# 31 warm-up matmuls instead of 26, and the first counts' weights moved to VectorE: one change to a recommendation kernel on eight cores

## The chip, the cores and the metric

The kernel runs on all 8 cores of one Trainium2 chip, each with 128 of the 1024 batch rows. The metric is the device time in microseconds (us) of the slowest core. Engines are named as the profile names them: PE is TensorE (PEld its weight loads), DVE is VectorE, ACT is ScalarE, POOL is GpSimd, SP is SyncE, which issues the loads from memory.

## The reference

```
mask    = sequence_ids != 0                                  # (1024, 200)
seq_emb = where(mask, item_embeddings[clip(sequence_ids-1, 0)], 0)
pooled  = seq_emb.sum(1) / max(mask.sum(1), 1)
user    = pooled @ W_rec.T + b_rec
retr    = item_embeddings[retrieved_indices].mean(1)         # 50 ids each
gate    = sigmoid(concat(user, retr) @ gate_W.T + gate_b)
logits  = (gate*user + (1-gate)*retr) @ proj_W.T + proj_b    # 12500 items, hidden 512
```

All data are float32.

## The kernel before, in words

No embedding row is gathered. Each core counts how often each of its 128 batch rows names each of the 12,500 items, once for the history and once for the retrieved ids, and then multiplies the counts with the whole embedding table.

**Counting.** The item number is split into a low part (0 to 127) and a high part (0 to 97). For batch rows in groups of 24, 24, 24, 24, 16, 8, 4 and 4, DVE compares the low parts with a ramp (`compare_lo`, L494), the high parts likewise (`compare_hi`, L484), and turns the low comparison into one-hot bytes (`lo_onehots`, L510). ACT turns the high comparison into one-hot bytes for the first four groups (`hi_onehots`, L329), DVE for the last four (L503). PE multiplies low with high one-hots, two matmuls for each batch row (`make_tables`, L624), into tables of up to 8 batch rows; there are 17 tables and three PSUM slots for them. ACT takes each table to the tile `counts` (`take_table`, L320). A count is one 16-bit word: its low byte counts the history, its high byte the retrieved ids.

PE runs matmuls on a tile of ones that nobody reads (`keep_busy`, L657; "fillers" below): `WARM_UP` = 26 of them ahead of the first group, 4 after each of the first three groups, and 5 after the last group. They write the PSUM bank of the history sum, which the first real matmul starts anew.

**Summing.** The embedding table comes in 49 units of 256 items by 512 values, 512 KB each, loaded by SP into 16 buffers. ACT copies a unit to a rounded high part (`split_high`, L343), DVE subtracts it from the raw values to get the low part (`split_low`, L523); the parts have 4 slots. The counts of the unit become float weights: the history half on DVE (`hist_weight`, L517), the retrieved half on ACT (`retr_weight`, L335). PE then runs 4 matmuls on the history sum and 4 on the retrieved sum (`sum_unit`, L638). Unit 0 is split during the counting (`EARLY_SPLITS` = 1): its high part by ACT after the first group's tables, its low part by DVE after the last comparison.

The order of each engine is written out by hand. After the last table, before the change:

```
ACT:  wait table_taken; retr_weight(0); split_high(1); retr_weight(1); split_high(2); ...
DVE:  wait table_taken; hist_weight(0) (waits for split_high(0));
      hist_weight(1), then split_low(1), each waiting for split_high(1); ...
PE:   unit u: wait low_ready u+1, hist_weight_ready u+1; 4 matmuls;
      wait retr_weight_ready u+1; 4 matmuls
```

SP's load of a unit waits until the low part of the unit that had its buffer before is done.

**After the sums** come the small products for user, gate and mix, and then the projection: 25 blocks of up to 512 items, whose weights are loaded, split and multiplied in the same way (L733 to L735), taken by ACT (L367) and stored by DMAs that ACT issues (L374).

Of the kernel before, what the change touches and what calls it, by code (L numbers as in the profile page):

```python
# [47 lines left out]
TABLE_SLOTS = 3  # L48


WARM_UP, BETWEEN, KEEP_BUSY = 26, {0: 4, 1: 4, 2: 4}, 5
NCOL = 512
NBLK = -(-ITEMS // NCOL)
LAST_COLS = ITEMS - (NBLK - 1) * NCOL
# [12 lines left out]
RAW, EXTRA, PARTS = 16, 8, 4  # L67
# [8 lines left out]
EARLY_SPLITS, SPLIT_AT = 1, 1  # L76
# [55 lines left out]
def build(nc, ids, emb, w_rec, b_rec, w_gate, b_gate, w_proj, b_proj, out):  # L132
    bias_dram = nc.dram_tensor("bias_dram", (3, ITEMS), BF16, kind="Internal").ap()
    with ExitStack() as ctx:
        def sb(name, shape, dt, stack=ctx):
            return stack.enter_context(nc.sbuf_tensor(name, shape, dt))

        def sem(name):
            return ctx.enter_context(nc.semaphore(name))
# [5 lines left out]
        weight = sb("weight", [P, PARTS, 2, 2, ROWS], F32R)  # L145
# [81 lines left out]
        count_bytes = counts.bitcast(U8).rearrange("p h (b c) -> p h c b", c=2)  # L227
# [23 lines left out]
        high_ready = sem("high_ready")  # L251
        low_ready = sem("low_ready")
        hist_weight_ready = sem("hist_weight_ready")
        retr_weight_ready = sem("retr_weight_ready")
        unit_used = sem("unit_used")
        hist_done = sem("hist_done")
        pooled_ready = sem("pooled_ready")
# [51 lines left out]
        def _(act):  # L309
# [6 lines left out]
            def take_table(i):  # L316

                _, first, stop = TABLE_SPANS[i]
                act.wait_ge(table_ready, i + 1)
                nc.scalar.activation(  # L320
                    counts[:, :, first:stop],
                    table[:, i % TABLE_SLOTS, 0:stop - first, 0:HI].rearrange("p b h -> p h b"),
                    ACT.Copy).then_inc(table_taken, 1)
# [8 lines left out]
            def retr_weight(u):  # L332


                nc.scalar.activation(weight[:, u % PARTS, :, 1, :], count_bytes[:, 2 * u:2 * u + 2, 1, :],  # L335
                                     ACT.Copy).then_inc(retr_weight_ready, 1)

            def split_high(u):
                act.wait_ge(raw_loaded[raw_slot(u)], 16 * raw_loads(u))
                if u >= PARTS:  # L340

                    act.wait_ge(unit_used, u - PARTS + 1)
                nc.scalar.activation(high[:, u % PARTS, 0:width(u)], raw_of(u)[:, 0:width(u)],  # L343
                                     ACT.Copy).then_inc(high_ready, 1)

            def store_bias():

                act.wait_ge(bias_ready, 1)
                act.dma_start(bias_dram.rearrange("j (p n) -> p j n", p=BIAS_P),
                              bias_part[0:BIAS_P, :, :]).then_inc(bias_stored, 16)  # L350

            def load_bias():
                act.wait_ge(bias_stored, 16)
                whole = bias_dram[:, 0:(NBLK - 1) * NCOL].rearrange("j (n c) -> j n c", c=NCOL)
                for r in range(QUARTERS):
                    act.dma_start(bias_row[QUARTER * r:QUARTER * r + 3, 0:NBLK // QUARTERS * NCOL],
                                  whole[:, r::QUARTERS, :]).then_inc(bias_loaded, 16)
                act.dma_start(bias_row[0:3, NBLK // QUARTERS * NCOL:], bias_dram[:, (NBLK - 1) * NCOL:])\
                    .then_inc(bias_loaded, 16)
# [36 lines left out]
            for u in range(E_UNITS):  # L396
                if u >= EARLY_SPLITS:
                    split_high(u)
                retr_weight(u)
                if u == BIAS_STORE:  # L400
                    store_bias()
                if u == BIAS_LOAD:
                    load_bias()
# [39 lines left out]
        def _(dve):  # L443
            steps = [0]

            def then(ins):

                steps[0] += 1
                ins.then_inc(dve_step, 1)
                dve.wait_ge(dve_step, steps[0])  # L450
# [20 lines left out]
            def count_ids():  # L471

                nc.vector.tensor_scalar(mask[:, :, :].rearrange("p t (s r) -> p s t r", r=SIDE),
                                        raw_ids[:, :].rearrange("p (s t r) -> p s t r", t=2, r=SIDE),
                                        0.0, None, ALU.not_equal).then_inc(mask_ready, 1)
# [36 lines left out]

            def hist_weight(u):


                dve.wait_ge(high_ready, u + 1)
                nc.vector.tensor_copy(weight[:, u % PARTS, :, 0, :], count_bytes[:, 2 * u:2 * u + 2, 0, :])\  # L517
                    .then_inc(hist_weight_ready, 1)

            def split_low(u):  # L520

                dve.wait_ge(high_ready, u + 1)
                nc.vector.tensor_tensor(low[:, u % PARTS, 0:width(u)], raw_of(u)[:, 0:width(u)],  # L523
                                        high[:, u % PARTS, 0:width(u)].bitcast(F32), ALU.subtract)\
                    .then_inc(low_ready, 1)

            def split_bias():

                dve.wait_ge(small_loaded, 48)
                whole, parts = bias_sb[0:BIAS_P, :], bias_part[0:BIAS_P, :, :]  # L530
                then(nc.vector.tensor_copy(parts[:, 0, :], whole))
                then(nc.vector.tensor_tensor(whole, whole, parts[:, 0, :], ALU.subtract))
                then(nc.vector.tensor_copy(parts[:, 1, :], whole))
                then(nc.vector.tensor_tensor(whole, whole, parts[:, 1, :], ALU.subtract))
                nc.vector.tensor_copy(parts[:, 2, :], whole).then_inc(bias_ready, 1)
# [24 lines left out]
            dve.wait_ge(table_taken, TABLES)  # L560
            for u in range(E_UNITS):
                hist_weight(u)
                if u >= EARLY_SPLITS:
                    split_low(u)
                if u == COUNT_AT:
                    count_ids()

                    dve.wait_ge(ramps_ready, 5)
                    nc.vector.tensor_tensor(ident[:, :], column[:, :], row_i[:, :].broadcast_to([P, P]),
                                            ALU.is_equal)  # L570
                if u == COUNT_AT + 4:
                    dve.wait_ge(count_ready, 1)
                    then(nc.vector.tensor_scalar(length[:, :], valid_count, 1.0, None, ALU.max))
                    nc.vector.reciprocal(recip[:, :], length[:, :]).then_inc(length_ready, 1)
                if u == BIAS_STORE - 4:
                    split_bias()
# [31 lines left out]
        def _(pe):  # L608
# [21 lines left out]
            def sum_unit(u, which):  # L630

                if which == 1:
                    pe.wait_ge(retr_weight_ready, u + 1)
                to = (hist_sum, retr_sum)[which]
                for t in range(2):
                    tile = 2 * u + t
                    for part in (high, low):
                        last = nc.tensor.matmul(  # L638
                            to, weight[:, u % PARTS, t, which, :],
                            part[:, u % PARTS, t * HID:(t + 1) * HID],  # L640
                            start=tile == 0 and part is high, stop=tile == HI - 1 and part is low)
                return last
# [26 lines left out]
            for u in range(E_UNITS - TAIL):  # L669
                pe.wait_ge(low_ready, u + 1)  # L670
                pe.wait_ge(hist_weight_ready, u + 1)
                sum_unit(u, 0)
                sum_unit(u, 1).then_inc(unit_used, 1)
                if u == COUNT_AT + 2:

                    pe.wait_ge(mask_ready, 1)
                    nc.tensor.matmul(valid_count, mask[0:TILE_HIST, 0, :], ones[0:TILE_HIST, 0:1], start=True, stop=False)
                    nc.tensor.matmul(valid_count, mask[0:TILE_HIST, 1, :], ones[0:TILE_HIST, 0:1], start=False, stop=True)\
                        .then_inc(count_ready, 1)
            for u in range(E_UNITS - TAIL, E_UNITS):  # L680
                pe.wait_ge(low_ready, u + 1)
                pe.wait_ge(hist_weight_ready, u + 1)
                last = sum_unit(u, 0)
# [39 lines left out]
            for n in range(NBLK):  # L723
# [3 lines left out]
                for k in range(KT):  # L727
                    u, t = E_UNITS + (n * KT + k) // 2, k % 2
# [54 lines left out]
```

## Time and profile before

| | us |
|---|---|
| median of 3 runs (lowest to highest) | 207.86 (207.39 to 207.94) |
| the profiled execution, slowest core | 207.79 |
| its span on the slowest core (core 2) | 206.0 |
| spans of cores 2 and 6 | 206.0, 205.9 |
| spans of the six other cores | 204.4 to 204.9 |
| PE busy on core 2 | 197.2 (96%) |
| DVE busy, ACT busy on core 2 | 161.9, 156.7 |
| mean DMA rate, read and written | 297 GB/s |

The span runs from a core's first to its last instruction; the device time holds 1.79 us more. The clock of PE that the trace reports is the granted share of 2.4 GHz: 1.00 is 2.4 GHz and 0.50 is 1.2 GHz. Matmuls overlap, so a matmul shown with 0.39 us can follow the one before by 0.23 us.

### The profile page before, as it was taken

The numbers are of one execution on the slowest core, as the hardware profiler recorded it, in microseconds if no ns is written. First come the engines' busy times: TensorE is split into PE (matmuls) and PEld (weight loads), VectorE is DVE, ScalarE is ACT, GpSimd is POOL, SyncE is SP. The second block draws the span as 40 slices with busy tenths as digits, with TensorE's granted clock in tenths as the row PEclk, the third lists the DMA queues.
The fourth block names the chain that finished last, engine by engine and source line by source line (L and its number), as shares of the span: only waits on it lengthen the run. The fifth ranks groups of instructions, "written<-read, shape, count | busy, mean of one in ns | idle before, by whom it ended". The sixth has DMA issues, their size and how long they took to land.

```text
span 206.0 us, 3008 instructions; the slowest of 8 cores (204.4 to 206.0 us)
## 1 busy us (share of the span) xinstructions
PE 197.2 (96%) x1122; PEld 158.3 (77%) x1122; DVE 161.9 (79%) x219; ACT 156.7 (76%) x210; POOL 1.4 (1%) x9
## 2 busy tenths in 40 slices
PE   7698799999999999999999999999999999999994
PEld 3287676788888888888888889878878787878873
DVE  4999979897798877777877725778888898797970
ACT  2789999777777777777777636278989898898961
POOL 2000000000000000000000000000000000000000
PEclk9969999999999999999999999999999999999999
DMA  5999989999999999999999999999999999993223
GB/s 106 317 305 318 340 297 327 332 333 366 313 312 328 284 304 278 303 319 344 321 300 318 345 364 329 338 318 332 351 343 316 321 319 312 294 388 150 107 102 123
DMA packets 17607, 61.38 MB, mean 298 GB/s; under 512 B 2672, under 2 KB 3256, under 8 KB 17336
## 3 DMA queue, kind: packets, MB, share of 16 engines
q1 hardware_dynamic: 15106, 54.63, 83.3%
q10 hardware_dynamic: 2486, 6.55, 8.0%
q8 instruction: 9, 0.15, 0.3%
q14 instruction: 6, 0.05, 0.1%
HBM read 54.70 MB, written 6.47 MB: 297 GB/s over the span
## 4 chain that ended last, share of the span: by engine, by line
PE 83%; ACT 9%; DVE 4%; DMA 1%; issue 1%; DVEq 0%; ACTq 0%
PE psum L638 41%; PE psum L733 12%; PE psum L735 11%; PE psum L734 11%; ACT counts L320 5%; ACT hi_word L329 2%; PE psum L624 2%; PE psum L710 2%; PE psum L716 2%; PE psum L699 2%; ACT high L343 1%; DVE hi_word L484 1%; DMA raw_ids<-ids 1%; PE psum L652 1%; DVE lo_word L494 1%
## 5 line engine op out<-in xcount | busy, mean ns | idle before, releaser
L343 ACT ACTIVATE high<-raw 128x1024 fp32r<-128x1024 f32 x81 | 85.8, 1059 | 24.7 <-PE psum L638 19.2
L523 DVE TENSOR_TENSOR low<-raw,high 128x1024 fp32r<-128x1024 f32 x81 | 98.9, 1221 | 6.6 <-ACT high L343 5.9
L638 PE MATMUL psum<-high,weight 128*128 128x512 f32 x196 | 76.7, 392 | 0.6 <-DVE low L523 0.4
L638 PE MATMUL psum<-low,weight 128*128 128x512 f32 x196 | 76.4, 390 | 0.0
L638 PEld LDWEIGHTS psum<-high,weight 128*128 128x128 f32 x196 | 36.8, 188 | 8.9 <-DVE low L523 0.8
L638 PEld LDWEIGHTS psum<-low,weight 128*128 128x128 f32 x196 | 36.8, 188 | 7.5
L733 PE MATMUL psum<-high,weight 128*128 128x512 f32 (+1 forms) x100 | 39.5, 395 | 0.0
L735 PE MATMUL psum<-high,weight 128*128 128x512 f32 (+1 forms) x100 | 38.6, 386 | 0.0
L734 PE MATMUL psum<-low,weight 128*128 128x512 f32 (+1 forms) x100 | 38.5, 385 | 0.0
L517 DVE CAST weight<-counts 128x256 fp32r<-128x256 uint8 x49 | 14.3, 292 | 16.1 <-ACT high L343 15.1
L523 DVE TENSOR_TENSOR low<-raw_extra,high 128x1024 fp32r<-128x1024 f32 (+1 forms) x18 | 20.7, 1156 | 5.4 <-ACT high L343 5.0
L733 PEld LDWEIGHTS psum<-high,weight 128*128 128x128 f32 x100 | 18.8, 188 | 5.2 <-issue 1.1
L343 ACT ACTIVATE high<-raw_extra 128x1024 fp32r<-128x1024 f32 (+1 forms) x18 | 17.9, 1001 | 5.9 <-PE psum L735 4.7
L735 PEld LDWEIGHTS psum<-high,weight 128*128 128x128 f32 x100 | 18.8, 188 | 3.9
L734 PEld LDWEIGHTS psum<-low,weight 128*128 128x128 f32 x100 | 18.8, 188 | 3.6
L335 ACT ACTIVATE weight<-counts 128x256 fp32r<-128x256 uint8 x49 | 19.6, 399 | 0.0
L624 PE MATMUL psum<-hi_word,lo_word 125*128 125x98 fp8e5 x256 | 14.0, 219 | 4.1 <-DVE lo_word L510 2.1
L624 PEld LDWEIGHTS psum<-hi_word,lo_word 125*128 125x128 fp8e5 x256 | 13.4, 103 | 5.9 <-issue 3.0
L367 ACT ACTIVATE stage<-psum 128x512 f32<-128x512 f32 (+1 forms) x25 | 14.3, 571 | 2.3 <-PE psum L735 2.3
L657 PE MATMUL psum<-ones 128*128 128x512 bf16 x43 | 11.7, 425 | 1.2 <-POOL ones L300 1.2
L320 ACT ACTIVATE counts<-psum 128x784 uint16<-128x784 f32 (+1 forms) x17 | 12.0, 821 | 0.8 <-PE psum L624 0.8
L329 ACT ACTIVATE hi_word<-hi_word,word_shift,word_factor 128x2352 uint16<-128x2352 uint16 x4 | 9.4, 2348 | 1.0 <-DVE hi_word L484 1.0
(65 smaller groups left out, 78.4 us busy)
## 6 DMA issues: line engine op xcount, KB each, us to landing
raw<-emb SPq DMA_DIRECT2D x49, 512.0 KB, 17.2
raw<-w_proj SPq DMA_DIRECT2D x32, 512.0 KB, 19.0
raw_extra<-w_proj SPq DMA_DIRECT2D x16, 512.0 KB, 16.8
logits<-stage ACTq DMA_DIRECT2D x11, 512.0 KB, 8.1
wgate_sb<-w_gate SPq DMA_DIRECT2D x1, 2048.0 KB, 20.2
wrec_sb<-w_rec SPq DMA_DIRECT2D x1, 1024.0 KB, 19.4
logits<-stage ACTq DMA_DIRECT2D x2, 256.0 KB, 2.1
raw_extra<-w_proj SPq DMA_DIRECT2D x2, 212.0 KB, 21.6
```

Source lines behind the costliest of these rows:

```text
L320: nc.scalar.activation(counts[:, :, first:stop], table[:, i % TABLE_SLOTS, 0:stop - first, 0:HI].rearrange("p b h -> p h b"), ACT.Copy).th ...
L329: nc.scalar.activation(words, words, ACT.Relu, scale=word_factor[:, :], bias=word_shift[:, :])\
L335: nc.scalar.activation(weight[:, u % PARTS, :, 1, :], count_bytes[:, 2 * u:2 * u + 2, 1, :], ACT.Copy).then_inc(retr_weight_ready, 1)
L343: nc.scalar.activation(high[:, u % PARTS, 0:width(u)], raw_of(u)[:, 0:width(u)], ACT.Copy).then_inc(high_ready, 1)
L367: nc.scalar.activation(stage[:, s, half * NCOL:half * NCOL + block_cols(n)], logits[n % 8][:, 0:block_cols(n)], ACT.Copy).then_inc(block_t ...
L517: nc.vector.tensor_copy(weight[:, u % PARTS, :, 0, :], count_bytes[:, 2 * u:2 * u + 2, 0, :])\
L523: nc.vector.tensor_tensor(low[:, u % PARTS, 0:width(u)], raw_of(u)[:, 0:width(u)], high[:, u % PARTS, 0:width(u)].bitcast(F32), ALU.subtract)\
L624: last = nc.tensor.matmul(table[:, i % TABLE_SLOTS, j, 0:HI], lo_bytes[0:TILE_IDS, g % ONEHOTS, half * SIDE + r, :], hi_bytes[0:TILE_IDS, ...
L638: last = nc.tensor.matmul(to, weight[:, u % PARTS, t, which, :], part[:, u % PARTS, t * HID:(t + 1) * HID], start=tile == 0 and part is hi ...
L733: nc.tensor.matmul(to, mix_high[:, k, :], w_high, start=False, stop=False)
L734: nc.tensor.matmul(to, mix_high[:, k, :], w_low, start=False, stop=False)
L735: last = nc.tensor.matmul(to, mix_low[:, k, :], w_high, start=False, stop=k == KT - 1)
```

## The change

There are five more fillers ahead of the first group. Unit 0's retrieved weights are made by DVE behind its history weights, with a semaphore of their own; ACT makes the retrieved weights from unit 1 on, and PE's counts on that semaphore shift by one. The history weights of units 0 to 3 no longer wait for the high part of their unit.

```
-WARM_UP, BETWEEN, KEEP_BUSY = 26, {0: 4, 1: 4, 2: 4}, 5
+WARM_UP, BETWEEN, KEEP_BUSY = 31, {0: 4, 1: 4, 2: 4}, 5
...
+        early_weight_ready = sem("early_weight_ready")
...
             for u in range(E_UNITS):
                 if u >= EARLY_SPLITS:
                     split_high(u)
-                retr_weight(u)
+                    retr_weight(u)
...
             def hist_weight(u):
-                dve.wait_ge(high_ready, u + 1)
+                if u >= PARTS:
+                    dve.wait_ge(high_ready, u + 1)
                 nc.vector.tensor_copy(weight[:, u % PARTS, :, 0, :], count_bytes[:, 2 * u:2 * u + 2, 0, :])\
                     .then_inc(hist_weight_ready, 1)
...
             for u in range(E_UNITS):
                 hist_weight(u)
-                if u >= EARLY_SPLITS:
+                if u < EARLY_SPLITS:
+                    nc.vector.tensor_copy(weight[:, u % PARTS, :, 1, :], count_bytes[:, 2 * u:2 * u + 2, 1, :])\
+                        .then_inc(early_weight_ready, 1)
+                else:
                     split_low(u)
...
                 if which == 1:
-                    pe.wait_ge(retr_weight_ready, u + 1)
+                    if u < EARLY_SPLITS:
+                        pe.wait_ge(early_weight_ready, u + 1)
+                    else:
+                        pe.wait_ge(retr_weight_ready, u - EARLY_SPLITS + 1)
```

## Rows read from the trace of the kernel before

**Rows 1.** The page of core 2: the chain that ended last, by engine

```profile
PE 83%; ACT 9%; DVE 4%; DMA 1%; issue 1%; DVEq 0%; ACTq 0%
```

**Rows 2.** Spans and mean granted clocks of three cores

```profile
core 0: 204.8 us, clock 1.000
...
core 2: 206.0 us, clock 0.991
...
core 6: 205.9 us, clock 0.990
```

**Rows 3.** Core 2, PE in order of time: start, length, work, idle before it

```profile
1.16 7.28 PE L657 MATMUL psum<-ones 128*128 128x512 bf16 x26 [1.16 <-POOL ones L300]
10.58 3.77 PE L624 MATMUL psum<-hi_word,lo_word 125*128 125x98 fp8e5 x48 [2.14 <-DVE lo_word L510]
...
17.39 1.03 PE L657 MATMUL psum<-ones 128*128 128x512 bf16 x4
...
28.99 1.24 PE L657 MATMUL psum<-ones 128*128 128x512 bf16 x5
```

**Rows 4.** Core 2, 12 to 13 us: busy PE, PEld, DVE, ACT, POOL; clock; DMA

```profile
12.00:13.00 1.00, 1.00 (x15) 1.00 (x14) 1.00 (x2) 0.75 (x2) 0.00 (x0) 0.50 0.98 356
```

**Rows 5.** PE first group, cores 0, 3, 6; core 7 with fillers

```profile
10.58 2.40 PE L624 MATMUL psum<-hi_word,lo_word 125*128 125x98 fp8e5 x48 [1.35 <-DVE lo_word L510]
...
10.17 2.40 PE L624 MATMUL psum<-hi_word,lo_word 125*128 125x98 fp8e5 x48 [1.66 <-DVE lo_word L510]
...
10.69 3.85 PE L624 MATMUL psum<-hi_word,lo_word 125*128 125x98 fp8e5 x48 [2.44 <-DVE lo_word L510]
...
1.16 8.54 PE L657 MATMUL psum<-ones 128*128 128x512 bf16 x26 [1.16 <-POOL ones L300]
10.13 2.40 PE L624 MATMUL psum<-hi_word,lo_word 125*128 125x98 fp8e5 x48 [0.43 <-DVE lo_word L510]
```

**Rows 6.** ACT takes the first three tables: core 2 (first, third), core 0 (all)

```profile
11.94 0.80 ACT L320 ACTIVATE counts<-psum 128x784 uint16<-128x784 f32 x1
...
14.39 0.82 ACT L320 ACTIVATE counts<-psum 128x784 uint16<-128x784 f32 x1 [0.48 <-PE psum L624]
...
11.94 2.23 ACT L320 ACTIVATE counts<-psum 128x784 uint16<-128x784 f32 x3
```

**Rows 7.** Core 0, the chain between 10 and 30 us, shares by line

```profile
by line: DVE lo_word L494 37.0%; DVE lo_word L510 24.6%; DVE hi_word L484 22.4%; DVE hi_word L503 6.8%; ACT high L343 4.8%; PE psum L624 2.8%; ACT counts L320 2.5%; ACT weight L335 2.1%; issue 1.2%
```

**Rows 8.** Core 0, timeline from the last table to unit 1's second matmul

```profile
29.12 0.42 ACT L335 ACTIVATE weight<-counts 128x256 fp32r<-128x256 uint8 x1
...
29.44 1.04 ACT L343 ACTIVATE high<-raw 128x1024 fp32r<-128x1024 f32 x1
...
30.52 0.29 DVE L517 CAST weight<-counts 128x256 fp32r<-128x256 uint8 x1 [1.10 <-ACT high L343]
...
30.73 1.22 DVE L523 TENSOR_TENSOR low<-raw,high 128x1024 fp32r<-128x1024 f32 x1
...
31.26 0.39 PE L638 MATMUL psum<-low,weight 128*128 128x512 f32 x1
...
32.00 0.50 PE L638 MATMUL psum<-high,weight 128*128 128x512 f32 x1 [0.34 <-DVE low L523]
...
32.33 0.40 PE L638 MATMUL psum<-low,weight 128*128 128x512 f32 x1
```

**Rows 9.** The longest piece of the chain, units 5 to 46: core 0, core 2

```profile
39.59 76.28 PE psum L638 x336
...
40.49 76.28 PE psum L638 x336
```

**Rows 10.** Start of the last store's issue on ACT's queue: core 0, core 2

```profile
202.64 0.34 ACTq L374 DMA_DIRECT2D logits<-stage  x1
...
203.57 0.34 ACTq L374 DMA_DIRECT2D logits<-stage  x1
```

**Rows 11.** Core 0, what SP's loads waited for: us, times, longest

```profile
SPq L283 <- DVE low L523: 96.7, 66, 7.4
```

## The prediction
> **What bounds the kernel now.** I read the chain of waits first. On core 2, the slowest, PE holds 83% of it and the DMAs 1% [rows 1]. Behind unit 4 PE runs without a stop: 336 matmuls in 76.28 us, the same number on core 0 [rows 9]. What can be won lies ahead of that, before 40.49 us; what starts PE's long run earlier ends the kernel earlier. Two cores show it. Core 0 starts it at 39.59, 0.90 us before core 2, and issues its last store at 202.64, core 2 at 203.57: 0.93 us apart [rows 9, 10]. The loads don't stand against it: SP waits for free buffers 66 times, 96.7 us in all [rows 11], so they are ahead of their use, and core 0 ran 0.9 us earlier on the same loads.
>
> Next, why core 2 is late. The view of all cores has cores 2 and 6 at 206.0 and 205.9 us with clocks of 0.991 and 0.990, core 0 at 204.8 with 1.000 [rows 2]. PE's timeline of core 2 has the place: the 26 fillers end early, PE idles 2.14 us, and the 48 matmuls of the first group then take 3.77 us [rows 3]; the granted clock is 0.50 there, the 1.2 GHz level [rows 4]. Core 6 idled 2.44 us and took 3.85. Cores 0, 3 and 7 idled 1.35, 1.66 and 0.43 and took 2.40, at the 2.4 GHz level all through [rows 5]. So in this execution an idle stretch of up to 1.66 us kept the clock and one of 2.14 us lost it. The slow group costs time through ACT: core 2's third table is taken at 14.39 to 15.21, core 0 has all three by 14.17 [rows 6]. From there ACT's order carries the delay to unit 0. On core 0 the chain between 10 and 30 us is DVE's comparisons, 91% over four lines, and ACT's tables have 2.5% [rows 7]: there DVE is the bound and the fillers are no part of it.
>
> Last, the start of the sums. On core 0 PE issues unit 0's last matmul at 31.26 and unit 1's first at 32.00, where the spacing is otherwise 0.23, and its second 0.33 later: it waited for unit 1's low part [rows 8].
>
> **The change, part by part.**
>
> *Five fillers.* Five fillers take 1.24 us and four 1.03 [rows 3], so one more costs 0.21 at full rate; five 1.05. They fill idle time on core 2 (2.14 becomes 1.09), core 6 (2.44 becomes 1.39) and core 0 (1.35 becomes 0.30). Both gaps of the slow cores come under the 1.66 us at which core 3 kept its clock [rows 5]. So I take it that the first group of cores 2 and 6 runs in 2.40 us and that these cores then go as core 0 does. From there DVE's chain sets the pace, so the gain is not the whole 1.37 us by which the group shortens, but the distance between core 2 and core 0: 0.93 us at the last store [rows 10]. Core 2 and core 0 begin the group at the same 10.58 us, so the pair is a fair one. Bounds: 0 if the clock falls all the same, 1.2 (206.0 less 204.8, which has 0.27 us of the last store's own scatter in it) at the top. On core 7 the fillers overrun: idle 0.43, added 1.05, so its first group starts 0.62 us late. That is cheap there: a third of the group, 0.80 us, gives the first table, and on core 0 that was at 11.38 while ACT took it at 11.94; after that core DVE's chain is the bound. Core 7 also begins 0.45 us ahead of core 0. I count 0, at most 0.1.
>
> The Trainium skill ("TensorE: Matmul & The Clock Gate", Part 1) adds that one kernel measured 6, 11 or 14 slow matmuls at its start in different runs. Here the 26 fillers take between 7.28 us (core 2) and 8.54 us (core 7) [rows 3, 5], in which the trace agrees that the slow part varies; that it varies from run to run no row here shows. By that page's 14 the sum stays as it is, since such a core has the least idle time.
>
> *Unit 0's retrieved weights leave ACT.* ACT started unit 1's high part at 29.44, behind the weights at 29.12 [rows 8]. It now starts at 29.12: 0.32 us earlier. On DVE the copy costs another 0.21 us behind the history weights (spacing of the copy at 30.52 and the subtraction at 30.73; 0.29 alone) [rows 8]; it lies under ACT's 1.04 us. PE wants it for its fifth matmul, some 0.9 us after its first; it is there about 0.4 us before.
>
> *Weights without a wait.* DVE made unit 1's history weights at 30.52, after ACT's high part, and began the subtraction at 30.73 [rows 8]. Without the wait the copy also lies under ACT's 1.04 us: three copies are at most 0.87 us from 29.12, done by 29.99, and the high part ends at 30.16. The subtraction gains 0.32 + 0.21 = 0.53 us, starts at 30.20, ends at 31.42, and PE's unit 1 starts at 31.47 in place of 32.00. PE itself is free for it at 31.26 + 0.23 = 31.49, so the next limit is met at the same moment: PE's own rate. The ceiling is 0.51 us of gap and 0.10 us of slow restart (0.33 less 0.23), 0.61 in all. I take 0.53; bounds 0.32 (only ACT's part counts) and 0.61. Units 2 and 3 change nothing: DVE needs 0.21 + 1.22 us a unit, PE 8 times 0.23 = 1.84, so DVE stays ahead, and the order on both engines is otherwise as before. PE's semaphore counts cost nothing; no DMA is moved, and SP's loads, which wait for DVE's subtraction, go out 0.53 us earlier with everything else.
>
> **The sum.** The profiled execution took 207.79 us, its span 206.0. 206.0 - 0.93 - 0.53 = 204.54 span; with the same 1.79 us around it 206.33, which I round to 206.35. That execution lies 0.07 us under the median of 207.86. Core 0 alone would come to 204.8 - 0.53 = 204.3, that is 206.1. A measurement of this kernel can tell about 0.3% from no change, 0.6 us: 207.24 is the border of faster, 208.48 that of slower.
>
> **The rivals.**
>
> *The weights bring nothing* (0.08). Another wait would take the place of the one removed: DVE's three copies and ACT's conversion both run at 29.12, and if they slowed each other the subtraction would start where it did. For it: nothing in the rows but the tight fit. Against it: before the change both engines read the counts at that time too, in 0.29 and 0.42 us. Time: 206.33 + 0.53 = 206.86.
>
> *The clock falls all the same* (0.06). One execution with eight gaps doesn't fix what the fall hangs on; if on some core in most runs the clock still falls, that core keeps its 0.93 us: 207.79 - 0.53 = 207.26, inside of no change, just. Against it: no core with a gap up to 1.66 us lost it, and the largest gap left would be 1.39. The Trainium skill (the same page, "Why this matters for your kernels") says to avoid idle gaps longer than any of these; by it none of the eight should have thrown the clock back and the fillers would buy nothing, which gives this rival's time. The trace doesn't agree: the clock was 0.50 after 2.14 us.
>
> *Neither does anything* (0.03): 207.79.
>
> *The fillers run late* (0.02), the case on the other side. A filler at the low clock takes longer. The 26 took 1.26 us more on core 7 than on core 2; 0.21 us for each further one at half rate makes that 6 fillers. If the clock rose only after them all, the last would end at about 1.16 + 31 x 0.42 = 14.2 us, and the first group would start 3.6 us late, still at half rate: 206.0 + 3.6 - 0.53 = 209.1 span, 210.9. It decides from the point where the overrun, less some 0.5 us of slack ahead of ACT, eats 0.93 + 0.53 us: a first group starting later than about 12.5 us, against 10.8 on core 7 by the numbers above. Nothing in the rows comes near it.
>
> **How the numbers follow.** The forecast has 0.81, with 206.35; the rivals 0.08, 0.06, 0.03 and 0.02. Its own bounds: down to 205.8 with 0.61 us from the weights and a shorter last store (0.27 us), up to 206.6 with 0.32 us. Taking in the first rival gives 205.8 to 206.95, which leaves out the other three, 0.11, and a little at the lower end. Faster by over 0.3% is the forecast and the first rival, 0.89; no change 0.09; slower 0.02.
>
> **What would show it.** Right: every core's clock at 1.000; the idle time ahead of the first group at most about 1.4 us and the group 2.40 us on every core; cores 2 and 6 level with the rest; ACT's high part of unit 1 right behind the last table; DVE's three copies in a row and no ACT-made wait before them; PE's units 0 and 1 at most 0.33 us apart; the 336 matmuls again 76.28 us. Wrong: a core with a first group of over 3 us; PE still waiting for DVE's low part of unit 1 by more than 0.1 us; a wait of ACT for a load; all spans down and the device time not.

## The result, and the profile after

| | before | after |
|---|---|---|
| device time, median (lowest to highest), 17 executions each | 207.48 (206.79 to 208.16) | 206.86 (206.28 to 207.84) |
| ratio | | 0.9968 (0.9955 to 0.998) |
| the same two kernels later, beside e5 to e8 below, 31 and 12 executions | 207.65 | 206.85, ratio 0.996 (0.9944 to 0.9975) |

The change is a gain of 0.6 to 0.8 us, 0.3 to 0.4%. The time, 206.86, is in the predicted range, 0.5 us over the point; the gain is four tenths to half of the 1.5 us forecast. The forecast's own bounds end at 206.6, so the time is in the range only because the range took in the first rival.

The profiled execution of the changed kernel took 207.84 us, as long as the one of before. The view of all cores shows why that says nothing of the change: seven cores end by 204.4 us, one at 206.0, and none has lost the clock.

```profile
core 0: 204.4 us, clock 1.000
core 1: 204.0 us, clock 1.000
core 2: 206.0 us, clock 1.000
core 3: 203.9 us, clock 1.000
...
core 6: 204.4 us, clock 1.000
core 7: 204.2 us, clock 1.000
```

**The fillers.** PE's timeline of core 4 (start, length, work) shows 31 fillers. The first group follows them with no idle time and takes 2.39 us, where core 2 of before took 3.77 [rows 3].

```profile
1.16 9.70 PE L666 MATMUL psum<-ones 128*128 128x512 bf16 x31 [1.16 <-POOL ones L301]
10.70 2.39 PE L630 MATMUL psum<-hi_word,lo_word 125*128 125x98 fp8e5 x48
```

**The weights.** Core 0's timeline from the last table on, the counterpart of [rows 8]:

```profile
29.26 1.06 ACT L344 ACTIVATE high<-raw 128x1024 fp32r<-128x1024 f32 x1
29.26 0.30 DVE L519 CAST weight<-counts 128x256 fp32r<-128x256 uint8 x1
29.47 0.29 DVE L567 CAST weight<-counts 128x256 fp32r<-128x256 uint8 x1
29.67 0.29 DVE L519 CAST weight<-counts 128x256 fp32r<-128x256 uint8 x1
...
30.35 1.23 DVE L525 TENSOR_TENSOR low<-raw,high 128x1024 fp32r<-128x1024 f32 x1 [0.39 <-ACT high L344]
...
31.39 0.39 PE L647 MATMUL psum<-low,weight 128*128 128x512 f32 x1
...
31.63 0.50 PE L647 MATMUL psum<-high,weight 128*128 128x512 f32 x1
31.69 1.22 DVE L525 TENSOR_TENSOR low<-raw,high 128x1024 fp32r<-128x1024 f32 x1
```

ACT's high part starts at once, DVE makes three copies in a row 0.2 us apart and then waits 0.39 us for ACT, and unit 1's first matmul follows unit 0's last by 0.24 us, against 0.74 before. The same shows at the far end: from unit 0's first matmul to the issue of the last store it took 173.07 to 173.16 us on all eight cores before, and 172.60 to 172.65 us on the seven cores after that no load delayed.

**The loads.** What is new is on core 2. The first row is from its waits (us in all, times, longest); the piece below it is from its chain:

```profile
ACT high L344 <- DMA raw<-emb: 7.7, 7, 2.1
```

```profile
38.69 50.90 PE psum L647 x224
...
93.26 21.44 DMA raw<-emb
114.72 1.07 ACT high L344
```

ACT waited for loads of the table seven times, and the chain goes through a load from 93 us on. Its piece of PE's sums ends at 89.6 us, but PE itself goes on without a stop for another 21 us. It stalls ahead of these two matmuls:

```profile
111.94 0.50 PE L647 MATMUL psum<-high,weight 128*128 128x512 f32 x1 [0.60 <-DVE low L525]
...
117.30 0.50 PE L647 MATMUL psum<-high,weight 128*128 128x512 f32 x1 [0.53 <-DVE low L525]
```

From unit 0's first matmul to the first transpose behind the sums it takes 90.79 us, on the other seven cores 88.65 to 88.70. In the stretches view (busy PE, PEld, DVE, ACT, POOL; clock; DMA share; GB/s) core 2 moved less for a while well ahead of that:

```profile
60.00:67.00 7.00, 7.00 (x33) 5.79 (x32) 5.65 (x8) 5.21 (x8) 0.00 (x0) 1.00 0.99 333
67.00:72.00 5.00, 5.00 (x24) 4.14 (x23) 4.04 (x6) 3.65 (x7) 0.00 (x0) 1.00 0.93 201
72.00:78.00 6.00, 6.00 (x28) 4.99 (x27) 4.53 (x7) 4.66 (x8) 0.00 (x0) 1.00 1.00 306
```

Core 0 moved 269 GB/s in the same five microseconds; 68 GB/s less over 5 us is 0.34 MB, two thirds of a unit. But that alone doesn't make the stall. Core 3 moved hardly more than core 2, never waited for a load of the table and ended first of all:

```profile
67.00:72.00 5.00, 5.00 (x24) 4.14 (x23) 4.08 (x6) 3.65 (x7) 0.00 (x0) 1.00 0.97 210
```

The two cores differ in the lead of their loads, that is the time from a unit's landing to the start of ACT's copy of it. At unit 20 it was 9.1 us on core 2 and 12.0 on core 3, at unit 33 0.8 and 5.6, at unit 41 nothing and 2.3. The lead shrinks on all cores and before the change too: the mean of the eight falls from 12.0 us at unit 20 to 2.9 at unit 48, the last, before, and from 10.3 to 0.7 after.

Cores 0 and 5 waited for loads too, 3.0 and 4.4 us in all, and end level with the rest: the part slots and PE's queue of work took it up. No core of before waited for such a load.

### The profile page after: what moved, and what is told of

Read it like the earlier page. It is cut to its first block, busy times and chain, and to the rows that moved or that the text cites. A ratio compares the mean times of both kernels' runs of the same rounds, so it can differ in the third digit from the quotient of the medians.

```text
span 206.0 us, 3018 instructions; the slowest of 8 cores (203.9 to 206.0 us)
## 1 busy us (share of the span) xinstructions
PE 198.1 (96%) x1127; PEld 157.2 (76%) x1127; DVE 161.8 (79%) x220; ACT 155.9 (76%) x209; POOL 1.4 (1%) x9
## 4 chain that ended last, share of the span: by engine, by line
PE 71%; DVE 14%; DMA 11%; ACT 2%; ACTq 1%; issue 0%; DVEq 0%
PE psum L647 30%; PE psum L742 12%; PE psum L744 11%; PE psum L743 11%; DMA raw<-emb 10%; DVE lo_word L495 4%; DVE hi_word L485 3%; DVE lo_word L511 2%; PE psum L725 2%; PE psum L719 2%; PE psum L708 2%; DVE low L525 2%; ACT high L344 1%; DMA raw_ids<-ids 1%; PE psum L661 1%; DVE hi_word L504 1%
## 5 line engine op out<-in xcount | busy, mean ns | idle before, releaser
L630 PEld LDWEIGHTS psum<-hi_word,lo_word 125*128 125x128 fp8e5 x256 | 12.0, 97 | 4.7 <-DVE lo_word L511 4.7
L630 PE MATMUL psum<-hi_word,lo_word 125*128 125x98 fp8e5 x256 | 12.9, 208 | 2.5 <-DVE lo_word L511 1.4
L666 PE MATMUL psum<-ones 128*128 128x512 bf16 x48 | 13.4, 434 | 1.2 <-POOL ones L301 1.2
L666 PEld LDWEIGHTS psum<-ones 128*128 128x128 bf16 x48 | 5.0, 109 | 7.3 <-issue 2.9
```

The lines of the kernel that those rows point to most:

```text
L630: last = nc.tensor.matmul(table[:, i % TABLE_SLOTS, j, 0:HI], lo_bytes[0:TILE_IDS, g % ONEHOTS, half * SIDE + r, :], hi_bytes[0:TILE_IDS, ...
L666: nc.tensor.matmul(hist_sum.rearrange("p (a b) -> p a b", b=P), ones[:, :], ones[:, :].unsqueeze(1).broadcast_to([P, HID // P, P]), start= ...
```

## The experiments

Twelve kernels ran in three batches of four. In the first and the third batch (e1 to e4, e9 to e12) PE's granted clock fell to 0.81 on most cores from 127 us on at the earliest, in the kernel before too; of their traces only what lies ahead of 120 us is read, where PE's clock does what it does elsewhere. Their device times decide nothing: medians of 213.36 (e1), 213.00 (e2), 212.29 (e3) and 212.50 us (e4) beside 212.89 of before, and of 214.77 (e9), 214.13 (e10), 215.04 (e11) and 215.79 us (e12) beside 214.79. Eight cores of each profiled execution were read, with these marks:

| run | fillers | weights' part | cores that lost the clock in the first group | unit 0's last to unit 1's first matmul, us | unit 0 to first transpose, us (cores that no load delayed) |
|---|---|---|---|---|---|
| before | 26 | none | 2 | 0.74 to 0.75 | 89.16 to 89.21 |
| after | 31 | both | 0 | 0.23 to 0.25 | 88.65 to 88.70 |
| e1 | 26 | none | 1 | 0.74 to 0.76 | 89.17 to 89.21 |
| e2, e9 | 31 | none | 0, 0 | 0.74 to 0.77 | 89.16 to 89.19 |
| e3, e10 | 26 | both | 1, 1 | 0.23 to 0.26 | 88.65 to 88.70 |
| e4, e5 | 31 | both | 0, 0 | 0.23 to 0.26 | 88.64 to 88.69 |
| e6 | 20 | both | 2 | 0.22 to 0.25 | 88.64 to 88.68 |
| e7 | 36 | both | 0 | 0.23 to 0.25 | 88.65 to 88.68 |
| e8 | 31 | both | 0 | 0.23 to 0.26 | 88.65 to 88.70 |
| e11 | 26 | retrieved weights on DVE alone | 0 | 0.43 to 0.45 | 88.85 to 88.90 |
| e12 | 26 | no wait alone | 1 | 0.53 to 0.56 | 88.97 to 89.01 |

**e1, the kernel before again.** No edit.

> The kernel before, unchanged, for the spans of its eight cores in several executions. Clock theory (a core whose idle time ahead of the first group is over some 2 us runs that group at 1.2 GHz and ends about 0.9 us late): in most executions one or two cores have a mean clock of 0.990 to 0.993 and a span of 205.5 to 206.2, the rest 204.3 to 204.9, and the ratio is 1.000. Load theory (the slowest core is made by late loads, not by the clock): the slowest core has a clock of 1.000 and ACT waits for a load on it.

One core of eight lost the clock, core 2 (start, length, work, idle before):

```profile
1.16 7.61 PE L657 MATMUL psum<-ones 128*128 128x512 bf16 x26 [1.16 <-POOL ones L300]
10.60 3.27 PE L624 MATMUL psum<-hi_word,lo_word 125*128 125x98 fp8e5 x48 [1.83 <-DVE lo_word L510]
```

It idled 1.83 us and ran part of the group slowly. Which core is the slowest the spans of this batch can't answer; the spans of before beside e5 do, below.

**e2 and e9, the fillers alone.** e9 is the same kernel as e2, in the third batch.

```
-WARM_UP, BETWEEN, KEEP_BUSY = 26, {0: 4, 1: 4, 2: 4}, 5
+WARM_UP, BETWEEN, KEEP_BUSY = 31, {0: 4, 1: 4, 2: 4}, 5
```

> Only the five more fillers. Clock theory: no core under 0.995; the group of 48 matmuls takes 2.4 us on all cores; the slowest core comes down to the level of the rest, so up to 0.9 us in executions where before lost the clock and nothing in the others: ratio 0.996 to 0.998. Load theory: nothing, ratio 0.999 to 1.001, and a slowest core with waits of ACT for loads.

> Only the five more fillers, timed once more. In 248 spans of the kernel before (31 executions) 69 had a clock under 0.995 and a mean of 205.8 us, the others 204.8; in 96 of the changed kernel none had. Theory that the fillers take away exactly this: no span with a clock under 0.995, kept cores as before, slowest core of an execution 205.84 less 0.3 to 0.5 on average, because without the lost clocks the latest of eight scattered cores still sets the time: ratio 0.9975 to 0.999. Forecast's sum (0.93 us less): 0.9955.

No core of sixteen lost the clock; the rest of the path to the sums is as before, 0.74 to 0.77 us and 89.16 to 89.19 us. In e2 14 spans of cores kept a clock of 0.995 or more to the end; they average 204.8 us, and 11 such spans of before in the same batch 204.7. So nothing shows that the fillers move a core that keeps its clock anyway. What the fillers alone are worth in device time was not measured.

**e3 and e10, the weights' part alone.** The changed kernel with 26 fillers; e10 is the same kernel, in the third batch.

```
-WARM_UP, BETWEEN, KEEP_BUSY = 31, {0: 4, 1: 4, 2: 4}, 5
+WARM_UP, BETWEEN, KEEP_BUSY = 26, {0: 4, 1: 4, 2: 4}, 5
```

> Only the weights' part, with 26 fillers. Theory that PE's start is worth what it gains: PE's unit 1 follows unit 0 at 0.24 us in place of 0.74, every core ends 0.51 us earlier, ratio 0.9975. Load theory: the 0.51 us is there at unit 1, and part of it is given back by waits of ACT for loads before unit 49, ratio 0.998 to 1.000.

> Only the weights' part, timed once more. If each core ends 0.51 us earlier, lost clock or not, the slowest does too: ratio 0.9975, about a quarter of the spans still with a clock under 0.995, and from unit 0's first matmul to the first transpose 88.66 us in place of 89.17 on every core. Rival (given back by loads): the ratio is 0.999 to 1.000 and some cores' 88.66 is longer.

The 0.51 us are there on all sixteen cores up to the first transpose, 88.65 to 88.70 us; four of the cores had ACT wait for loads, 0.6 to 1.1 us, and gave nothing back. One core in each run lost the clock: this part doesn't bear on it. Core 1 of e3, from 12 to 13 us:

```profile
12.00:13.00 1.00, 1.00 (x15) 1.00 (x14) 1.00 (x2) 0.58 (x1) 0.00 (x0) 0.50 0.73 279
```

**e4 and e5, the changed kernel again.** No edit.

> The changed kernel again. If the two parts add up: the product of the ratios of its two halves, 0.994 to 0.997. Load theory: in this execution or another some cores have a span over 204.9 with waits of ACT for loads between 60 and 115 us, while cores without such waits end at 203.9 to 204.5.

> The changed kernel again, on another chip if one is given. Forecast's theory: ratio 0.995 to 0.998 against before, no clock under 0.995, spans of the cores 203.9 to 204.9, where a core's span follows the start of its first group (10.0 to 11.0 us, set by the arrival of its ids). Load theory: the slowest core in some executions is one whose ACT waited for loads, over 205.0.

In e5's batch the clock held on all cores, and it gives the main count. Of before's 248 spans (31 executions of 8 cores) 69 had a clock under 0.995; their mean is 205.8 us, that of the 121 with a clock of 1.000 is 204.8. 27 of the 31 executions had at least one such core and average 207.74 us; the 4 without average 206.95. Those four are as fast as the changed kernel (206.91 on average) though they lack the weights' 0.51 us; it may be that no core loses its clock when the ids come early on all of them, but no trace shows one of the four. Of the changed kernel's 96 spans none had a clock under 0.995, and none in the 18 executions of the first measurement. Its slowest core is one of ordinary scatter: 205.11 us on average over 12 executions, against 205.84 before.

Where that scatter comes from shows in e5's profiled execution: core 2 and core 6, first the last store's issue, then the spans.

```profile
201.93 0.34 ACTq L375 DMA_DIRECT2D logits<-stage  x1
...
202.25 0.34 ACTq L375 DMA_DIRECT2D logits<-stage  x1
```

```profile
core 2: 204.1 us, clock 1.000
...
core 6: 205.1 us, clock 0.998
```

Core 6 issues its last store 0.32 us after core 2, because its unit 0 started at 29.62 us, as its ids came later, and core 2's at 29.32; and its last store took 2.85 us to the end of the span, core 2's 2.17. On the cores of all runs where the first group waited for its data and kept the clock, it started between 10.00 and 10.98 us, as the ids came, and unit 0 followed some 18.98 us later. None of the three cores over 204.8 us in e5 had waited for a load.

**e6, 20 fillers.**

```
-WARM_UP, BETWEEN, KEEP_BUSY = 31, {0: 4, 1: 4, 2: 4}, 5
+WARM_UP, BETWEEN, KEEP_BUSY = 20, {0: 4, 1: 4, 2: 4}, 5
```

> The changed kernel with 20 fillers, five and six fewer than before's and eleven fewer than its own. The idle time ahead of the first group becomes about 2.0 to 3.8 us. If an idle stretch of over 1.8 us is what loses the clock, nearly all cores run the first group at 1.2 GHz in 3.6 us and start unit 0 about 0.9 us late, and the device time is 0.4 to 0.6% over the changed kernel's. If the idle stretch is not the cause, about one core in six loses it, as with 26 fillers (4 of 24 cores).

207.20 us, ratio to before 0.9978 (0.9963 to 0.9994), in the same batch as e5: 0.35 us over the changed kernel. In the mean of twelve executions each it is 0.29 us, with a standard error of 0.15; against all 32 executions of e5, e7 and e8, which lost no clock, 0.31 with 0.13. 40 of its 96 spans had a clock under 0.995, 42%, where 26 fillers gave 28% and 31 none. So fewer fillers lose more clocks, but neither nearly all nor one in six. The two cores below, 2 and 4, idled far longer than the 1.83 us of e1, and only core 2 lost the clock (0.992; its fillers behind the group started 3.58 us after the group, core 4's 2.24). The view ends inside the group, so it counts 23 and 32 of the 48 matmuls:

```profile
1.17 5.96 PE L666 MATMUL psum<-ones 128*128 128x512 bf16 x20 [1.17 <-POOL ones L301]
10.54 1.73 PE L630 MATMUL psum<-hi_word,lo_word 125*128 125x98 fp8e5 x23 [3.42 <-DVE lo_word L511]
```

```profile
1.16 6.51 PE L666 MATMUL psum<-ones 128*128 128x512 bf16 x20 [1.16 <-POOL ones L301]
10.54 1.65 PE L630 MATMUL psum<-hi_word,lo_word 125*128 125x98 fp8e5 x32 [2.87 <-DVE lo_word L511]
```

The length of the idle stretch alone doesn't decide.

**e7, 36 fillers.**

```
-WARM_UP, BETWEEN, KEEP_BUSY = 31, {0: 4, 1: 4, 2: 4}, 5
+WARM_UP, BETWEEN, KEEP_BUSY = 36, {0: 4, 1: 4, 2: 4}, 5
```

> The changed kernel with 36 fillers. They end at 10.5 to 12.1 us, so the first group starts up to 1.3 us after its data on cores whose clock rose late. Forecast's theory: some 0.5 us of slack ahead of ACT and DVE's chain hide most of it, so unit 0 starts at most 0.5 us later on the worst core and the device time is within 0.2% of the changed kernel. Rival (no slack): unit 0 starts as late as the group does, up to 1.3 us, 0.4% slower.

206.88 us, ratio 0.9962 (0.9947 to 0.9978), as the changed kernel; no clock lost. Core 0, where the fillers ended last:

```profile
1.16 10.54 PE L666 MATMUL psum<-ones 128*128 128x512 bf16 x36 [1.16 <-POOL ones L301]
11.54 2.39 PE L630 MATMUL psum<-hi_word,lo_word 125*128 125x98 fp8e5 x48
```

The group starts at 11.54 us and unit 0 at 30.01, 18.47 us later, against 18.98 us where the group waits for its data. So 0.51 us of overrun are free, and what is beyond them is paid: with the latest data seen (10.98 us) unit 0 would start at 29.96. That is about the latest core of these eight, and so 36 fillers cost the slowest core nothing that shows. They do cost the average core: its span is 204.7 us in e7, 204.5 in e5.

**e8, the early loads later.** The eight projection units loaded among the table's go behind units 41 to 48.

```
-        if u >= RAW + 4 and u % 4 == 0 and w < E_UNITS + EXTRA:
+        if u >= 41 and w < E_UNITS + EXTRA:
```

> The changed kernel with the eight early loads of projection weights moved from behind units 20, 24, ... 48 to behind units 41 to 48. Load theory: they compete with the table's loads until unit 40; without them no core's ACT waits for a load of the table, the slowest core comes down by up to 0.5 us on average, ratio to before 0.992 to 0.995. Rival (the slowest core is the one whose ids came last): device time as the changed kernel's, within 0.1%.

206.75 us, ratio 0.9961 (0.9943 to 0.998): as e5. Three of eight cores still had ACT wait for a load, 0.5 to 1.6 us, with no later end of the sums, and one of the 12 executions had a core at 206.4 us. So late loads don't set the usual time. The competing loads do use up the lead, though. Without them it stays, 10.2 us at unit 20 and 11.7 at unit 40 in the mean of the cores, where e5 falls from 10.9 to 3.5. Then all eight come behind units 41 to 48, and at unit 48 it is 0.7 (e5: 1.1). The three waits are for that last unit, as on core 1:

```profile
112.88 1.06 ACT L344 ACTIVATE high<-raw 128x1024 fp32r<-128x1024 f32 x1 [1.56 <-DMA raw<-emb]
```

The edit moved the shortage to the end of the table and did not remove it.

**e11 and e12, one half of the weights' part each.** e11 is e3 with the wait put back; e12 is before without it.

```
 e11, against e3
             def hist_weight(u):
-                if u >= PARTS:
-                    dve.wait_ge(high_ready, u + 1)
+                dve.wait_ge(high_ready, u + 1)
```

```
 e12, against the kernel before
             def hist_weight(u):
-                dve.wait_ge(high_ready, u + 1)
+                if u >= PARTS:
+                    dve.wait_ge(high_ready, u + 1)
```

> 26 fillers, unit 0's retrieved weights on VectorE, but every history weight with its wait as before. Forecast's theory: only ACT's 0.32 us come off the chain to unit 1: the gap between unit 0's last matmul and unit 1's first goes from 0.74 to 0.42 us, unit 0 to first transpose from 89.17 to 88.85. Rival (ACT's part counts for nothing because DVE's copy is in the way): 0.74 and 89.17.

> 26 fillers, unit 0's retrieved weights on ScalarE as before, history weights of units 0 to 3 without a wait. Forecast's theory: only DVE's 0.21 us come off: gap 0.53, unit 0 to first transpose 88.96. Rival (PE's weight loads need the counts' weights early, so the copy was the whole wait): gap 0.24 and 88.66.

e11 saves 0.31 us (89.17 to 88.86), e12 0.19 (to 88.98), and both parts together 0.51. In e11 on core 0, DVE's copy for unit 1 again stands between ACT's high part and the subtraction, and PE's unit 1 starts 0.45 us behind unit 0's last matmul:

```profile
28.78 1.06 ACT L344 ACTIVATE high<-raw 128x1024 fp32r<-128x1024 f32 x1
...
29.87 0.29 DVE L517 CAST weight<-counts 128x256 fp32r<-128x256 uint8 x1 [0.60 <-ACT high L344]
...
30.08 1.22 DVE L523 TENSOR_TENSOR low<-raw,high 128x1024 fp32r<-128x1024 f32 x1
...
30.91 0.39 PE L645 MATMUL psum<-low,weight 128*128 128x512 f32 x1
...
31.36 0.50 PE L645 MATMUL psum<-high,weight 128*128 128x512 f32 x1
```

## Why the prediction held, and where it did not

**The weights' part: right in the terms of its sum.** ACT's 0.32 us measured 0.31, DVE's 0.21 measured 0.19, the sum of 0.53 measured 0.51, and PE's own rate was met at the same moment as forecast. The third copy on DVE was free; the retrieved weights were there 0.9 us ahead of PE's fifth matmul on core 0, not 0.4. The rival in which the weights bring nothing is out, and it is the traces that rule it out: its time, 206.86, is exactly the median measured.

**The five fillers keep the clock: right.** None of 96 spans lost it against 69 of 248. What the loss costs a core differs: in the six cores with 26 fillers whose trace shows it, unit 0 starts 19.35 to 19.97 us behind the group, 0.37 to 0.99 more than the 18.98 of the others and 0.80 in the mean. So the forecast's 0.93, "the distance between core 2 and core 0", is the size of a full loss. The spans that lost it average 1.0 us more than those with a clock of 1.000; some of that is that such cores also had their ids late (their groups start at 10.54 us in the mean). The overrun was rightly taken as free; e7 sizes the slack at 0.51 us.

**The step that failed in size is the sum.** It took "206.0 - 0.93 - 0.53 = 204.54" for the slowest core. That is an ordinary core: the seven undelayed cores of after end at 203.9 to 204.4 us. The metric is the latest of eight, and without a lost clock the latest is made by the ids' arrival, which moves a core by up to 1 us, and by the last store, 2.1 to 2.8 us long. It averages 205.11 us, 0.6 more. So the slowest core fell by 0.73 us (205.84 to 205.11), not by 1.46. The weights' 0.51 us reach every core, which leaves about 0.2 us of the slowest core's mean for the fillers' 0.93. That share comes by subtraction; no run measures it alone. The medians of one batch point the same way with other kernels: before to e6 (weights, more lost clocks) 0.45 us, e6 to e5 (no lost clocks) 0.35 us. The fillers' term should have been the difference between two latest-of-eight, and the profile had the spans for it: six cores from 204.4 to 204.9 us, with their groups starting anywhere from 10.13 to 10.58 us.

**The base was high.** The three runs shown had a median of 207.86 us; 17 executions gave 207.48 and the 31 of the later batch 207.65. About 0.2 to 0.4 us of the forecast gain was that. Of the bounds, the lower one doesn't add up either: 206.33 less 0.08 and 0.27 is 206.0, not 205.8. Nothing hangs on it here.

**"They are ahead of their use" was too strong.** SP's waits for free buffers showed that loads are issued as early as buffers allow, not how late they land. Of the 112 cores profiled with either kernel or a variant, ACT waited for a load of the table on 22, on 21 of them at no cost to the sums' end, and one paid 2.1 us. It was in no rival, only among the signs of being wrong ("a wait of ACT for a load"), and that sign came on three cores of the changed kernel's profile; it moved the profiled execution and not the median. The step behind it, that the loads "go out 0.53 us earlier with everything else", held for the issue at first and not for the landing. With the whole part at 26 or 31 fillers (e3, e4, e10) unit 20's load was issued 0.2 to 0.5 us earlier than without it (e1, e2, e9), but the last unit landed at 110.1 to 110.3 us against 110.0 to 110.2, all in the mean of eight cores. Its lead was 1.4 to 1.6 us with the part and 2.0 without. So the earlier start was paid out of the lead. That it brings more waits fits the counts, 1 core of 32 without the part and 21 of 80 with it, but the batches are mixed in them, and it is not shown.

**The rule from the gaps was right for this change and wrong as a rule.** With 26 fillers, cores that idled up to 1.78 us kept the clock and those at 1.83 us and more lost it, in 48 cores of six profiled executions without an exception. With 20 fillers, cores kept it at 2.87 us and lost it at 3.23. What the fall hangs on beside the idle time is left open; in e6 the two cores that lost it were the two whose fillers ended first, at 7.13 and 6.95 us, but they were also the two that idled longest. The Trainium skill ("TensorE: Matmul & The Clock Gate", "Why this matters for your kernels") warns of idle stretches longer than the 2.14 us of [rows 3]. The trace doesn't agree, as the clock was 0.50 behind that stretch [rows 4], and the measurement decides. That page's remark that the number of slow matmuls at the start varies from run to run (Part 1) is borne out: the same 31 fillers took 8.16 to 9.80 us in the traces.

Left open are the device time of each half of the change by itself, why the loads of cores 2 and 3 fell to 201 and 210 GB/s at 67 us, and why core 2's loads had the least lead from the start.

## What to carry to other kernels

Where the metric is the slowest of several cores, a stall that strikes some cores is worth only what separates them from the next latest core: work out the latest of all cores with and without it. Count in the profiles of all cores how often it strikes, and don't take one execution's slowest core for the usual one. Two short waits in line ahead of a long busy stretch of the bounding engine, here 0.31 and 0.19 us, come off the end in full, until that engine's own rate is met. But transfers that the DMA engines can't bring sooner don't follow: look at how far ahead of its use the last load lands, as an earlier start comes out of that.

## What the runs showed of the hardware that was not expected

The fall of PE's clock in the first group differs between executions of one kernel: 28% of the spans of cores with 26 fillers have it, 42% with 20, none with 31 or 36, and an idle stretch of 2.87 us can pass where one of 1.83 us does not. In one execution two cores fell to 201 and 210 GB/s for 5 us, with their DMA engines 93 and 97% busy, while the other six moved 265 to 292; one of the two waited for loads between 91 and 115 us, the other never.
